# When the recurrence weights and output keys are loaded: after a count of transposes, or after the last of 64 row gathers

## The diff under test

The four loads that begin with `Wx` no longer wait for eight transposes. They wait for the landing of the last eight gathers, one on each of the eight semaphores that the 64 gathers share in turn, so for all 64. The wait for twelve transposes ahead of the first part of `kout` is dropped, as that load stands behind the others in the same queue. The second part of `kout` is issued as before.

```diff
             e.wait_ge(s["a_dn"], NBK)
-            e.wait_ge(s["c_tr"], 8)
+            for j in range(56, 64):
+                e.wait_ge(s[f"xs{j % 8}"], row_count(j))
             e.dma_start(Wx, I["Wx"]).then_inc(s["wx"], 16)
             e.dma_start(lbr, I["lb"]).then_inc(s["wx"], 16)
             e.dma_start(h0, I["h0T"]).then_inc(s["wx"], 16)
             e.dma_start(Wh, I["Wh"]).then_inc(s["wx"], 16)
             e.wait_ge(s["kc_mm"], 4)
-            e.wait_ge(s["c_tr"], 12)
             e.dma_start(kout[:, 10:32], I["kout"][:, 10:32]).then_inc(s["kout"], 16)
             e.wait_ge(s["sh_dn"], 16)
             e.dma_start(kout[:, 0:10], I["kout"][:, 0:10]).then_inc(s["kout"], 16)
```

## The program it belongs to

```python
# layer 0: a mixture of 8 experts (2 chosen per row), 4096 rows of 256
shared = silu(xf @ w1) * (xf @ w3) @ w2
routed = einsum('ne,enc->nc', combine, y)      # combine: two gates per row, rest 0
cond = (shared + routed) / 3
x = x + L0_ffn(cond)        # batch norm, product keys: top 8 of 4096 key_in/key_out rows per head
# layer 1: an LSTM over 256 steps (Wx, Wh, b), then attention and a second mixture of experts
xW = einsum('ntd,dk->ntk', x, Wx) + b
a  = xw_t + prev_h @ Wh     # each step
```

## Where the time went without the edit

| what | number |
|---|---|
| median time | 3008.17 us |
| profiled execution: its own time, its span | 3011.83 us, 3010.0 us |
| TensorE busy, VectorE busy | 95%, 64% of the span |
| issues on SyncE's queue: Wx, lb, h0, Wh | 297.08, 297.46, 297.93, 298.41 us (1024, 512, 16, 1024 KB) |
| issue of kout rows 10 to 31 (2816 KB), of rows 0 to 9 (1280 KB) | 321.08 us, 359.82 us |
| DMA traffic at 280 to 290, 300 to 305, 325 to 330, 330 to 335 us | 79, 410, 431, 82 GB/s |
| granted TensorE clock at 340 to 345, 345 to 350, 350 to 360 us | 1.00, 0.99, 0.83 |
| last statement of VectorE ahead of its wait for these loads (L769), first after it (L772) | 366.17 us, 366.44 us |
| first matmul of the next stage | 361.33 us |

### Profiler output for the unedited kernel

One profiled execution on the slowest core, in us unless ns is written; L12 is line 12 of the kernel. 1 busy time (PEld: TensorE's weight loads), 2 busy tenths in 40 slices (PEclk: granted clock), 3 DMA queues, 4 the chain that ended last, 5 costly groups with the idle time before them and its releaser, 6 DMA issues.

```text
span 3010.0 us, 72632 instructions
## 1 busy us (share of the span) xinstructions
PE 2847.0 (95%) x28542; PEld 2195.2 (73%) x28542; DVE 1924.8 (64%) x6596; ACT 1204.8 (40%) x2713; POOL 479.8 (16%) x608
## 2 busy tenths in 40 slices
PE   8999869999999999999999999968999849999998
PEld 4895458777777777777777777546666539999998
DVE  4563477777777777777777777465777654444443
ACT  1332222333333343434333343235555515555554
POOL 0555200000000000000000000022343302333333
PEclk9999989999999999999999999999999969999999
DMA  3553300101010100101010101111221131222222
GB/s 140 177 155 91 126 1 23 33 23 33 23 33 23 33 30 26 37 23 33 23 33 23 33 23 33 36 36 40 70 89 55 52 118 31 39 37 36 40 36 32
DMA packets 94322, 148.90 MB, mean 49 GB/s; under 512 B 20048, under 2 KB 76240, under 8 KB 90896
## 3 DMA queue, kind: packets, MB, share of 16 engines
q1 hardware_dynamic: 73728, 107.83, 10.8%
q0 software_dynamic: 20112, 36.40, 5.9%
q10 hardware_dynamic: 144, 0.03, 0.0%
HBM read 95.93 MB, written 48.27 MB: 48 GB/s over the span
## 4 chain that ended last, share of the span: by engine, by line
PE 85%; DVE 6%; DMA 5%; ACT 2%; issue 2%; SPq 0%; POOL 0%; POOLq 0%; DVEq 0%; ACTq 0%
PE ps L1003 16%; PE ps L822 15%; PE ps L2053 9%; PE ps L1068 8%; PE ps L2068 8%; PE ps L1037 4%; PE ps L984 4%; DMA arena<-ys_scratch,arena 3%; PE ps L418 2%; PE ps L429 2%; PE ps L1545 2%; PE ps L852 2%; PE ps L853 2%; PE ps L1501 1%; PE ps L1441 1%
## 5 line engine op out<-in xcount | busy, mean ns | idle before, releaser
L822 PEld LDWEIGHTS ps<-arena 128*128 128x128 f32 x4096 | 538.9, 193 | 30.2 <-ACT arena L830 3.3
L1003 PE MATMUL ps<-arena 128*128 128x256 f32 x2048 | 550.2, 392 | 2.0 <-DVE arena L1013 1.0
L822 PE MATMUL ps<-arena 128*128 128x128 f32 x4096 | 541.9, 277 | 2.9 <-ACT arena L830 2.9
L1003 PEld LDWEIGHTS ps<-arena 128*128 128x128 f32 x2048 | 354.8, 190 | 163.5 <-issue 133.3
L830 ACT ACTIVATE arena<-ps 128x256 f32<-128x256 f32 x512 | 196.0, 383 | 548.2 <-PE ps L822 547.9
L1068 PE MATMUL ps<-arena 128*16 128x256 f32 x4096 | 271.5, 383 | 11.3 <-DVE arena L1098 10.7
L2053 PE MATMUL ps<-arena 128*128 128x128 f32 x2272 | 268.2, 277 | 0.7 <-DVE arena L2125 0.7
L2053 PEld LDWEIGHTS ps<-arena 128*128 128x128 f32 x2272 | 262.2, 194 | 1.1 <-DVE arena L2125 1.1
L1786 POOL MEMSET arena<- 128x3072 f32 x1 | 2.7, 2657 | 1604.2 <-PE ps L1003 1604.2
L2068 PE MATMUL ps<-arena 128*128 128x256 f32 x1136 | 256.8, 379 | 0.0
L1089 DVE SCALAR_TENSOR_TENSOR arena<-arena 128x128 f32<-128x128 f32 x256 | 73.7, 288 | 281.2 <-ACT arena L1080 281.2
(11 more groups left out here) (286 smaller groups left out, 4696.9 us busy)
## 6 DMA issues: line engine op xcount, KB each, us to landing
xw_scratch<-arena SPq DMA_DIRECT2D x32, 512.0 KB, 2.7
arena<-xw_scratch SPq DMA_DIRECT2D x256, 64.0 KB, 2.7
arena<-in_W SPq DMA_DIRECT2D x16, 1024.0 KB, 5.2
ys_scratch<-arena SPq DMA_DIRECT2D x71, 128.0 KB
xn_scratch<-arena SPq DMA_DIRECT2D x32, 129.0 KB, 2.6
arena<-in_xT SPq DMA_DIRECT2D x8, 512.0 KB, 8.5
arena<-in_kinT SPq DMA_DIRECT2D x8, 512.0 KB
arena<-in_xtb SPq DMA_DIRECT2D x32, 128.0 KB, 2.2
```

Of the source, the lines that this page charges most:

```text
L822: m = e.matmul(bank(b)[:, 128 * i:128 * i + 128], kin[:, k, 2 * jp + i, :], xcT[:, k, 128 * blk:128 * blk + 128], start=(k == 0), stop=(k ...
L1003: m = e.matmul(bank(7)[:, 0:256], G[blk % 2][:, j, :], kout[:, j, :], start=(j == 0), stop=(j == 31))
```

## A guess before measuring

TensorE bounds the first stage's end while gathered rows come in time. Stalls of 8.74 us plus 1.35 us of clock give some 10.1 us, less a microsecond or two in the next stage: 2998.4 us, range 2995 to 3003.

## On the chip

About level: a run takes 0.36% less time than it did.

The kernel after takes 2997.43 us (median of 7 runs, 2995.81 to 3000.01). Beside it the kernel before took 3007.98 us (7 runs). The ratio is 0.9964, 95% interval 0.9955 to 0.9973: 10.55 us less.

What follows compares the result with a forecast made beforehand.

Steps and rivals of the forecast that it cites:

- The cause: End of the first stage: bulk loads slow the gathers, late gathers stop TensorE; its three stalls of 8.74 us go.
- The gathers' pace: Gathers from 40 to the last take some 36.2 us, not 46.38; the last is issued about 10 us earlier, at 333.
- The room left for the last group: Last gather lands by 335.5, TensorE's up projections end at about 341.7, so the last group's transposes wait for nothing.
- The clock: Last transposes (1.94 us against 1.09) and down matmuls (7.63 against 7.13) no longer run slowed: another 1.35 us.
- The price: Wx to Wh start at 335.5, need about 6 us; kout's first part done by 350; VectorE wants weights at about 356.
- The other side of the forecast: Gathers stay slow for another reason, weights land after 366, batch norm waits some 5 us: about 3013 us; slower 0.02.
- The next stage: The stage after the first is unchanged and keeps the gain, less a microsecond or two where a clock dip falls otherwise.

## Review

### Why the prediction was right, and where its steps were off

The forecast was 2998.4 us, 9.6 under the measured kernel before; the time is 2997.43 us.

**The cause.** It was said that bulk loads slow the gathers and that late gathers stop TensorE at the end of the first stage. That is what holds: bulk loads that run beside the gathers delay them, and the late gathers stop TensorE. It is the main cause of the measured 10.55 us. Before, TensorE stood 1.21, 2.18 and 5.35 us ahead of three groups of transposes, 8.74 in all. After, it stands at none of them, and the stretch from the transposes of group 2 (of 0 to 7) to the first matmul of the next stage is 62.69 us against 73.13, 10.44 less. With kout's first part (2816 KB) alone put back to its early place the kernel took 3006.91 us and its stalls were 6.91 us. With Wx, lb, h0 and Wh (2.5 MB) alone put back it took 3003.63 us, with 3.27 us of stalls. With that part of kout loaded twice at the early place it took 3014.94 us, with 11.38 us of stalls. Over the kernel after, these three and the kernel before, the stretch and the median rise together: 62.69, 68.00, 71.56, 73.13 and 78.18 us for 2997.4, 3003.6, 3006.9, 3008.4 and 3014.9. The median less the stretch is 2934.7 to 2936.8 us in all five, so what the loads cost lies in this stretch, to within some 2 us.

**The gathers' pace.** The last gather was forecast to be issued at 333 us, 10 us earlier. It was issued at 331.78, but 1.8 us of that were gained ahead of the change's place; over the gathers 40 to 63 the saving was 9.0 us, against the 10.2 worked out from the pace of the gathers before them. The pace of the undisturbed gathers was 1.63 us (37.39 over 23) and not 1.57.

**The room left for the last group.** It was said that the last transposes would wait for nothing. They don't, but nearly: the last gather lands some 2.7 us after its issue, at 334.5, and ScalarE and VectorE take the next 4.8 us until the transposes start at 339.31. TensorE comes out of its up projections at that very moment. The forecast set the landing at 335.5 against 341.7, when TensorE would be free, and left out those 4.8 us, so it saw more room than there was. Of the 1.4 us that would have been left, 0.8 went because the last gather landed later than forecast and 0.6 because TensorE was free earlier, both counted from the transposes of group 2. That the stall came out at nothing, and not at a few tenths, is luck: with all loads moved on to the end of the stage's matmuls the gathers end 0.5 us earlier in the trace and TensorE reaches this place 0.9 us earlier, and there is a stall of 0.45 us.

**The clock.** 1.35 us were forecast for matmuls that no longer run slowed, and 0.77 us (transposes) and 0.50 us (down matmuls) came, 1.27 in all. With the stalls of 8.74 us that is 10.01 of the 10.44 us; the other 0.43 us are small differences around the three stalls for which the forecast had no term. The granted clock shows it, before and then after (columns: busy time of TensorE, its weight loads, VectorE, ScalarE and GpSimd, then the granted clock, the DMA share and GB/s):

```profile
345.00:350.00 5.00, 0.09 (x1) 0.00 (x0) 2.58 (x6) 2.40 (x6) 0.00 (x0) 0.99 0.01 3
350.00:355.00 5.00, 4.57 (x14) 3.10 (x15) 2.68 (x5) 0.38 (x1) 0.00 (x0) 0.66 0.00 0
```

```profile
340.00:345.00 5.00, 5.00 (x15) 2.44 (x15) 1.71 (x4) 0.60 (x1) 0.00 (x0) 1.00 1.04 437
345.00:350.00 5.00, 3.47 (x12) 1.63 (x11) 2.05 (x4) 0.60 (x1) 0.00 (x0) 1.00 1.02 401
```

A share of 0.66 is a stretch spent partly at 1.2 and partly at 2.4 GHz, behind a stall of 5.35 us. Without the stall TensorE keeps 2.4 GHz through the down matmuls, while 437 GB/s go by.

**The price.** The later weights were said to cost nothing, as they would be in place by 343 or so and VectorE would want them at about 356. The trace has Wh, the last of them, issued at 335.86 and landed 7.4 us later, at 343.3; VectorE's first statement behind that wait starts at 354.19 without standing. The first part of kout landed at 350.0, as forecast. With all loads moved 12.6 us further, to the end of the stage's matmuls, the kernel took 3000.51 us and the stretch 2.3 us more, none of it through the weights: VectorE waited 1.83 us for them, and TensorE no longer than after the change. 1.82 us of it came from SyncE, which had six loads to issue at the stage's end before the next stage could start, and 0.45 us from a stall ahead of the last transposes. The other side of the forecast, a batch norm held up some 5 us by late weights (3013 us), needs loads later still, even beyond that run's.

**The next stage.** The gain was said to hold there, less a microsecond or two where a clock dip falls otherwise. It holds: from about 500 us on, the two traces keep their distance. The one thing that differs on the way is a run of 32 matmuls (L822) on the chain, 5.48 us long before and 3.85 after, with a granted clock of 0.69 and 1.00. So a clock dip did fall otherwise, but to the good of the kernel after. It was 5.48 us in three other kernels (kout's first part alone put back to its place, that part loaded twice, all loads at the end of the stage's matmuls) and 3.85 in a fourth (Wx, lb, h0 and Wh alone put back), so it doesn't follow the place of the loads. Its share in the medians stays open; it can't be large, as the stretch ahead of it accounts for 10.44 of the 10.55 us.

### How the loads slow the gathers

In the kernel before, the load of 2816 KB issued at 321.08 us took 10.2 us, and the gather of 128 KB issued at 321.76 took 8.70 instead of 2.7. It landed about 0.8 us ahead of the load, so it didn't simply queue behind it. The packets in the trace show more. From 322 to 331 us the load moved in 128 packets of 22528 bytes, 836 ns each in the median. The gathers' 95 packets of 4096 bytes started among them from 323 us on and took 159 ns each in the median, the same as at 280 to 297 us with no load beside them. So the gathers' packets weren't slower; they came later, as the 16 DMA engines were full (a busy share of 1.01 at 325 to 330 us, against 0.26 right behind the load). A slower memory is not what the packets show. The Trainium skill, page "DMA: Bandwidth & Descriptors", section "Queues, rings and completion order", says that each DMA engine goes round its queues one packet at a time. By that rule each packet of a gather waits for a packet of the load, and the trace agrees in so far as the two kinds start in turn and the gather ended before the load. The same page of the Trainium skill, section "Issuing engines are not separate DMA queues", says that transfers end up on the same 16 engines whichever engine issues them. The trace agrees: SyncE's loads slow GpSimd's gathers (9.0 us over 23 gathers). Moving the loads to another engine's queue was not tried.

### What to carry to other kernels

Where a chain of small gathers with few in flight feeds the engine that bounds the kernel, try holding bulk loads back until the last gather has landed, if their first reader leaves room. Take as room the whole way from landing to use, with the engines between (here 4.8 us behind the last gather), not the landing alone. But don't push the loads up against a point where all engines meet: the queue that issues them must get there too, and six issues instead of one held this one up by 1.8 us.

### What the runs showed that I had not expected

- The cost of a stall on TensorE is more than its length. The down matmuls behind stalls of 2.58, 6.27, 6.35 and 5.35 us took 8.82, 8.22, 8.40 and 7.63 us, against 7.13 behind none. The shortest of the four, with Wx, lb, h0 and Wh alone put back, has the slowest down matmuls. Its transposes took 1.16 us, as behind no stall, and all of its time at the lowered clock fell on busy matmuls:

```profile
345.00:350.00 5.00, 5.00 (x8) 2.20 (x9) 1.08 (x2) 0.00 (x0) 0.00 (x0) 0.66 0.46 198
```

Behind the other three the transposes were slow too (1.94 us). So the whole loss to the clock was 1.69 us there and 1.86, 2.04 and 1.27 us behind the others.

- Two loads of 2.5 and 2.8 MB don't slow the gathers alike. At 297 us the four smaller loads cost the gathers 3.6 us, and the one of 2816 KB at 319 us cost 6.3. The packets differ: 8192 bytes and 312 ns each for Wx and Wh, 22528 bytes and 836 ns for kout. That fits gathers that wait for a packet in turn, but no run changed the size of the packets alone.
- An issue of a load on SyncE is not free: six in a row at the end of the stage took 0.33 to 0.68 us each. With six of them there instead of one, TensorE stood 3.35 us ahead of the next stage's first matmul instead of 1.53.
